# Layer 0's projections: Q's stacked parts placed by on-chip DMA, first half of the sequence first, weight codes joined as nibbles

### What is the reference?

```python
xn = layernorm(x)
# attention: 32 heads of 16, ONE shared K and V head (wkv0 is 512 x 32), ALiBi bias, causal
q = (xn @ Wq).reshape(s, 32, 16);  k, v = split(xn @ Wkv)
out = softmax(q k^T / 4 + slope * (kpos - qpos), causal) v      # then @ Wo
# beside it a dense layer whose weights are codes: 4 bit planes of int32 words, 32 codes a word
idx = sum(((qweight[p] >> j) & 1) << p for p in 0..3)           # 512 x 512 codes, 0..15
y_l = xn @ take_along_axis(lut4, idx).T                         # y_h (8 bits) where |xn| > 64
x = x + attention + where(mask, y_h, y_l) + bias
```

### What was edited?

1. Q's parts are placed by DMA: `sel`, `place_q`, the 192 matmuls and 64 copies are gone. The columns of Wq are reordered while they are split (ScalarE and GpSimd read them with a stride), so that the 128 partitions of a projection are feature by head; one DMA takes a part [128, 512] to 16 rows of `qstack` for 8 heads. Seven DMAs for each of 8 units (`NQ`; 4 groups of 8 heads by 2 blocks), from a ring of four slots (`QRING`). Units are ordered block first: n = 0 to 3 are block 0.
2. TensorE: six tiles turned, K block 0, Q unit 0, the last two tiles turned, Q units 1 to 3, K block 1, V turned, Q units 4 to 7. The first scores wait for K's copies, the last Q unit's first rest (it frees the banks) and, two groups at a time, for `q_placed` of block 0; block 1 is asked for at tile 1.
3. ScalarE's squares move behind K's second block. SP requests the bias before `qaux`, `kaux` and the table, and Wo only after the codes are made.
4. Codes: all four planes are shifted, masked and joined to words of eight nibbles with 10 instructions, and taken out with 10 more, in groups 1 to 5 of tile 0. GpSimd makes the one-hots (128x512) and adds them, 64 of each, half of them before Wo's split, half behind it.
5. The test for rows over the threshold (`flag`) moves behind tile 1's first maxima; loops of 8 groups at the start are written out.

```diff
@@ SP
+            for n in range(NQ):
+                qt, b = n % QT, n // QT
+                for part in range(3):
+                    sp.wait_ge(kq_part[part], q_index(n) + 1)
+                    for r, taken in enumerate(QPARTS):
+                        if taken == part:
+                            sp.dma_start(qstack[HD0 * r:HD0 * (r + 1), 8 * qt:8 * qt + 8, b * BLK:(b + 1) * BLK],
+                                         q_slot(part, n)).then_inc(q_placed[n], 16)
+            def load_wo():
+                sp.wait_ge(idx_ready, 1)
+                sp.dma_start(woraw, ...).then_inc(wo_in, 16)
             for t in range(ST):
                 sp.wait_ge(m_split, 3 * t + 3)
...
                     sp.dma_start(qstack[K_ROWS + i:K_ROWS + i + 1, :, t * P:(t + 1) * P], mrows[:, i, :]).then_inc(m_rows, 16)
+                if t == 0:
+                    load_wo()
@@ TensorE
-            norm.tensor(nc, pe, range(ST))
+            norm.tensor(nc, pe, range(EARLY))
...
+            project_k(0)
             pe.wait_ge(wq_low, DT)
             project_q(0)
+            norm.tensor(nc, pe, range(EARLY, ST))
+            for n in range(1, QT):
+                project_q(n)
+            project_k(1)
...
-            for qt in range(4):
-                if qt < 3:
-                    project_q(qt + 1)
-                place_q(qt)
+            for n in range(QT, NQ):
+                project_q(n)
...
-            all_placed(pe)
-            with pe.Fori(0, HG0) as hg:
+            pe.wait_ge(kq_rest, NB + NQ)
+            pe.wait_ge(v_ready, 1)
+            for hg in range(HG0):
+                if hg % 2 == 0:
+                    pe.wait_ge(q_placed[hg // 2], Q_PLACED)
                 for j in range(4):
                     m_scores(0, hg * 4 + j, j)
@@ all that use a slot
+        def slot_free(eng, n):
+            if n >= QRING:
+                eng.wait_ge(q_placed[n - QRING], Q_PLACED)
@@ VectorE
+            def shift_planes():
...
+                for k in range(4):
+                    bit_op(nc.vector.tensor_scalar(shifted[:, :, k, :], planes, k, None, ALU.logical_shift_right))
+            def mask_planes():
+                flat = bits[:, 0:16 * DT * WORDS]
+                bit_op(nc.vector.tensor_tensor(flat, flat, nibble[:, 0:1].to_broadcast([P, 16 * DT * WORDS]), ALU.bitwise_and))
+            def join_planes():
+                for level in range(1, 4):
+                    bit_op(nc.vector.tensor_scalar(shifted[:, level, :, :], shifted[:, level, :, :], level, None, ALU.logical_shift_left))
+                bit_op(nc.vector.tensor_tensor(shifted[:, 0:2, :, :], shifted[:, 0:2, :, :], shifted[:, 2:4, :, :], ALU.bitwise_or))
+                bit_op(nc.vector.tensor_tensor(shifted[:, 0, :, :], shifted[:, 0, :, :], shifted[:, 1, :, :], ALU.bitwise_or))
+            def take_codes(half):
+                for i in range(4):
+                    bit_op(nc.vector.tensor_scalar(taken[:, :, 4 * i:4 * i + 4].rearrange("p w k -> p k w"), shifted[:, 0, :, :],
+                                                   4 * (4 * half + i), 15, ALU.logical_shift_right, ALU.bitwise_and))
+                bit_op(nc.vector.tensor_copy(idx[:].rearrange("p (w j) -> p w j", j=32)[:, :, 16 * half:16 * half + 16], taken))
@@ GpSimd
+            def codes(c0, c1):
+                for c in range(c0, c1):
+                    for ot in range(DT):
+                        k = DT * c + ot
+                        pool.wait_ge(wl_step, k + 1)
+                        nc.gpsimd.tensor_scalar(onehot[:], idx[:, ot * D:(ot + 1) * D], float(c), lutl[:, ot, c:c + 1],
+                                                ALU.is_equal, ALU.mult).then_inc(hot_made, 1)
+                        pool.wait_ge(hot_made, k + 1)
+                        nc.gpsimd.tensor_tensor(wl[:, ot, :], wl[:, ot, :], onehot[:], ALU.add).then_inc(wl_step, 1)
...
+            codes(0, CODES_L // 2)
             for c in range(DT):
                 pool.wait_ge(wo_high, c + 1)
                 nc.gpsimd.tensor_tensor(wol[:, c, :], woraw[:, c, :], woh[:, c, :].bitcast(F32), ALU.subtract).then_inc(wo_low, 1)
+            codes(CODES_L // 2, CODES_L)
```

More of the change, by code:

```diff
@@ L244, in layer0 @@
             rest = sbe("rest", [P, 2, BLK])
-            parts_sb = [sbe(f"part{i}", [P, 2, S], BF16) for i in range(3)]
-            sel = sbe("sel", [P, 8, 3, AUX], BF16)
+            kparts = [sbe(f"kpart{i}", [P, S], BF16) for i in range(3)]
+            qparts = [sbe(f"qpart{i}", [P, QRING, BLK], BF16) for i in range(3)]
         with ExitStack() as late:
@@ L748, in _ @@
-            dve.wait_ge(qw_in, 16)
-            dve.wait_ge(norm.turned, ST)
-            dve.wait_ge(esq_ready, ST)
-            take_bits(0, range(32))
-            add_plane(0)
-            for b in range(NB):
+            nc.vector.memset(nibble[:, 0:1], 0x1111).then_inc(bit_step, 1)
+            dve.wait_ge(bit_step, 1)
+            nc.vector.tensor_scalar(nibble[:, 1:2], nibble[:, 0:1], 16, None, ALU.logical_shift_left).then_inc(bit_step, 1)
+            dve.wait_ge(bit_step, 2)
+            nc.vector.tensor_tensor(nibble[:, 0:1], nibble[:, 0:1], nibble[:, 1:2], ALU.bitwise_or).then_inc(bit_step, 1)
@@ L754, in _, with k_parts @@
+            def k_parts(b):
                 dve.wait_ge(k_ps, b + 1)
                 cols = slice(b * BLK, (b + 1) * BLK)
[L756 to L763 removed]
@@ L787, in _ @@
-            dve.wait_ge(lut_in, 16)
-            for half in range(2):
-                nc.vector.tensor_copy(lut2[:].rearrange("p c (o i) -> p c o i", i=2)[:, :, :, half], lutl[:].rearrange("p o c -> p c o")).then_inc(lut2_made, 1)
-            dve.wait_ge(lut2_made, 2)
-            def codes(t, hg):
-                n = CODES_AT[t]
-                for i in range(n):
-                    k = hg * n + (HG0 * sum(CODES_AT[:t]) + i)
-                    if not (isinstance(k, int) and k == i):
-                        dve.wait_ge(wl_step, k + (1 if i == 0 else 0))
-                    c = sum(CODES_AT[:t]) + i
-                    part = slice(hg * CUT, (hg + 1) * CUT) if isinstance(hg, int) else bass.ds(hg * CUT, CUT)
-                    entry = slice(hg, hg + 1) if isinstance(hg, int) else bass.ds(hg, 1)
-                    nc.vector.tensor_scalar(onehot[:, i % 2, :], idx[:, part], float(c), lut2[:, c, entry],
-                                            ALU.is_equal, ALU.mult).then_inc(hot_made, 1)
+                n = k_index(b)
@@ new lines, in k_parts @@
+                parts(bank(b), 1.0, n, *(part[:, cols] for part in kparts))
+                for i in range(3):
+                    dve.wait_ge(kq_part[i], n + 1)
+                whole = tri(ST - 1)
+                for lo, hi in ((0, 32), (32, 64), (64, 96), (96, AUX)):
+                    part = KPARTS[lo // HD0]
+                    nc.vector.tensor_copy(kstack[lo:hi, whole + b * BLK:whole + (b + 1) * BLK], kparts[part][lo:hi, cols]).then_inc(k_placed, 1)
+                dve.wait_ge(k_placed, 8 * b + 4)
@@ new lines, in k_parts, with q_parts @@
+                for t in range(4 * b, min(4 * b + 4, ST - 1)):
+                    nc.vector.tensor_copy(kstack[0:AUX, tri(t):tri(t + 1)], kstack[0:AUX, whole:whole + (t + 1) * P]).then_inc(k_placed, 1)
+            def q_parts(n):
+                dve.wait_ge(q_ps, n + 1)
+                slot_free(dve, n)
+                parts(q_bank(n), HD0 ** -0.5, q_index(n), *(q_slot(part, n) for part in range(3)))
+            k_parts(0)
+            for n in range(QT):
+                q_parts(n)
+            k_parts(1)
@@ new lines, in _, with bit_op @@
+            for n in range(QT, NQ):
+                q_parts(n)
+            shifted = bits[:, 0:16 * DT * WORDS].rearrange("p (l k w) -> p l k w", l=4, k=4)
+            taken = bits[:, 16 * DT * WORDS:32 * DT * WORDS].rearrange("p (w j) -> p w j", j=16)
+            bit_count = Count(bit_step)
+            bit_count.n = 3
+            def bit_op(ins):
+                dve.wait_ge(bit_step, bit_count.inc(ins))
+            def shift_planes():
+                dve.wait_ge(qw_in, 16)
+                dve.wait_ge(norm.turned, ST)
+                dve.wait_ge(esq_ready, ST)
+                planes = qw[:, 0:4, :, :].rearrange("p l c w -> p l (c w)")
+                for k in range(4):
+                    bit_op(nc.vector.tensor_scalar(shifted[:, :, k, :], planes, k, None, ALU.logical_shift_right))
@@ L868, in group @@
                     normalise(t, hg)
-                codes(t, hg)
-            for t in range(ST):
+            for hg in range(HG0):
+                group(0, hg)
+                code_steps(hg)
+            for t in range(1, ST):
                 if t == DT:
```

232 lines of the change are left out of this document (83 added, 149 removed).

### Where does the old version spend its time?

The page is one execution under the profiler, slowest core; times in us unless marked ns, Lnnn a source line. Parts: engine busy times, 40 slices in busy tenths (PEclk is TensorE's granted clock), DMA queues, the critical chain, the costliest instruction groups (busy, mean ns, idle before and its releaser), DMA issues. The chain is left out here.

```text
span 1872.5 us, 34346 instructions
## 1 busy us (share of the span) xinstructions
PE 1738.1 (93%) x11175; PEld 1288.9 (69%) x11175; DVE 1219.5 (65%) x2274; ACT 734.8 (39%) x1546; POOL 696.2 (37%) x806
## 2 busy tenths in 40 slices
PE   4988999999978999999999999999999999989998
PEld 3643343333756887887887878878878878767776
DVE  7778888854476666676676676676676576554444
ACT  4424455567014514514515515415425425432211
POOL 3002422115055355354354255255265254132332
PEclk9988999999989999999999999999999999989999
DMA  5000000000020000000001001001001001021101
GB/s 136 1 1 2 2 2 2 2 2 12 1 71 24 18 18 24 18 17 29 13 17 30 12 18 35 7 18 35 6 18 41 1 18 52 1 56 41 34 30 45
DMA packets 30797, 42.45 MB, mean 23 GB/s; under 512 B 11493, under 2 KB 12741, under 8 KB 30645
## 3 DMA queue, kind: packets, MB, share of 16 engines
q1 hardware_dynamic: 30666, 40.55, 7.6%
HBM read 38.25 MB, written 2.10 MB: 22 GB/s over the span
## 5 line engine op out<-in xcount | busy, mean ns | idle before, releaser
L1460 DVE TENSOR_TENSOR ptnl<-ps,ptnh 128x512 fp32r<-128x512 f32 (+1 forms) x320 | 203.8, 637 | 135.7 <-ACT ptnh L1378 130.0
L1378 ACT ACTIVATE ptnh<-ps 128x512 fp32r<-128x512 f32 (+1 forms) x320 | 177.6, 555 | 268.2 <-PE ps L1304 265.0
L69 PE MATMUL ps<-xth,wh 128*128 128x512 f32 (+1 forms) x560 | 224.9, 402 | 5.7 <-POOL wl L1875 4.1
L670 ACT ACTIVATE pt<-ps 128x512 f32<-128x512 f32 x288 | 171.8, 597 | 134.1 <-PE ps L485 83.9
L71 PE MATMUL ps<-xth,wl 128*128 128x512 f32 (+1 forms) x560 | 222.3, 397 | 0.0
L70 PE MATMUL ps<-xtl,wh 128*128 128x512 f32 (+1 forms) x560 | 222.1, 397 | 0.0
L978 POOL TENSOR_TENSOR wl<-wl,onehot 128x256 f32 (+1 forms) x128 | 94.0, 734 | 324.7 <-DVE onehot L802 315.1
L818 DVE TENSOR_REDUCE negm<-ps 128x128 f32 (+14 forms) x256 | 184.1, 753 | 43.4 <-PE ps L463 39.7
L1448 DVE TENSOR_REDUCE negm<-ps 128x1 f32<-128x768 f32 (+3 forms) x224 | 183.5, 819 | 37.4 <-PE ps L1282 34.8
L69 PE MATMUL ps<-ptnh,vh 128*128 128x256 f32 x576 | 183.7, 319 | 10.2 <-DVE ptnl L1460 9.7
L71 PE MATMUL ps<-ptnh,vl 128*128 128x256 f32 x576 | 161.3, 280 | 0.0
(11 more groups left out here) (212 smaller groups left out, 3926.5 us busy)
## 6 DMA issues: line engine op xcount, KB each, us to landing
raw<-in_w SPq DMA_DIRECT2D x48, 256.0 KB, 2.6
raw<-in_wo SPq DMA_DIRECT2D x32, 256.0 KB, 2.5
raw<-in_gate_main SPq DMA_DIRECT2D x10, 256.0 KB, 2.6
raw<-in_up_main SPq DMA_DIRECT2D x10, 256.0 KB, 2.8
raw<-in_down_main SPq DMA_DIRECT2D x10, 256.0 KB, 2.6
resid<-in_x SPq DMA_DIRECT2D x4, 512.0 KB, 5.2
out<-resid SPq DMA_DIRECT2D x8, 256.0 KB, 2.0
wl<-in_wq SPq DMA_DIRECT2D x1, 1024.0 KB, 7.9
```

The source lines that it names most:

```text
L69: pe.matmul(out, lh, rh, start=first, stop=False)
L670: nc.scalar.activation(pt[:, at, :], ps[:, TB[at], :], ACT.Exp).then_inc(exp_done, 1)
L1378: nc.scalar.activation(ptnh[:, i % PT_RING, 0:w], ps[:, b, 0:w], ACT.Copy).then_inc(high_ready, 1)
L1460: nc.vector.tensor_tensor(ptnl[:, i % PT_RING, 0:w], ps[:, b, 0:w], ptnh[:, i % PT_RING, 0:w].bitcast(F32), ALU.subtract).then_inc(low_rea ...
```

### How long did it take before?

| | us |
|---|---|
| median of 3 runs | 1873.23 (1873.21 to 1874.83) |
| the profiled execution | 1874.25 |
| its span | 1872.5 |

### What was expected?

It took TensorE's work on Q, mostly 192 placement matmuls, to delay layer 0's transposed scores. Terms -28.4, +5, -5, -1.5, +1 sum to -28.9; 1874.25 less that and 1.0 gives 1844.4 us; range 1833 to 1858, wider 1813 to 1863.

### Did it help?

Faster: a run takes 0.91% less time than it did.

| us | before | after |
|---|---|---|
| median of the runs | 1873.22 (1872.79 to 1874.83, 4 runs) | 1856.17 (1854.87 to 1859.11, 4 runs) |
| the profiled execution | 1874.25 | 1854.87 |
| its span | 1872.5 | 1853.1 |

The ratio of the times is 0.9909, with a 95% interval from 0.9893 to 0.9925. The change makes the kernel 17 us faster; the forecast was 28.8 us, to 1844.4.

A forecast was written before the change was run, and what follows sets the result against it.

The forecast's parts named there:

- 1. The front: Before the scores: K and Q projected earlier, strided weight copies cost 0, first Q transfer runs from 35.5 us.
- 2. The transfers: Q's 56 DMAs, 1.15 us each, hold the maxima's rows; transposed scores start at 102.0 instead of 130.4: -28.4 us.
- 3. The codes in tile 0: VectorE's 20 code instructions in tile 0, priced at 10 us, less dropped one-hots and idle time: +5 us.
- 4. The one-hots: Tiles 1 to 3: VectorE loses 14 us of one-hots, TensorE is next to bound: -5 us.
- The end: End of layer 0's attention: TensorE's wait for the last code addition and some tile 7 waits go: -1.5 us.
- 5. GpSimd: GpSimd's code steps at 2.2 us each, hidden before tile 4 asks for Wo's split unless over 3.05 us: 0.
- GpSimd late: Rival: a GpSimd step of 3.6 us makes tile 4 wait, 17.6 us more, 1862 us; chance 0.05.
- 6. TensorE's clock: TensorE stands still before tile 0 and has gaps in it, so its clock may be lower: +1 us.

The follow-up runs named there:

- e5: The changed kernel with the same bytes of Q's transfers written into 112 partitions a DMA instead of 16 (transposed scores come out wrong); 1838.5 us, one run.
- e8: e2 with the rows of tile 0's maxima issued on ScalarE's queue instead of SP's; 1838.9 us, ratio 0.9804 to the kernel before.
- e10: e8 with SP issuing a Q transfer only when the third before it has landed, so at most three in flight; 1826.7 us, ratio 0.9753.
- e9: e2 with the one-hots back on VectorE, dealt over the groups as in the kernel before, additions on GpSimd; 1846.1 us, ratio 0.9843.
- e2: The changed kernel with VectorE's code instructions moved from tile 0 to behind Q units 5 to 7, where it waits for ring slots; 1836.4 us, ratio 0.9798.
- e1: The changed kernel with GpSimd splitting Wo after 5 codes instead of 8; 1846.1 us, ratio 0.9848.
- e6: The changed kernel with GpSimd's comparison in other forms for codes from 10 on (comparison alone, f32 input, one product alone; weights come out wrong); 1860.0 us, one run.
- e11: The changed kernel with GpSimd's comparison in other forms for codes from 8 on (constant factor, two products, bf16 or f32; weights come out wrong); 1859.6 us, one run.
- e3: The changed kernel with SP sending the rows of tile 0's maxima ahead of Q's last three units; 1840.6 us, ratio 0.9823.
- e7: The changed kernel with the edits of e2 and e3 together; 1838.0 us, ratio 0.98.
- e4: The changed kernel with the three transfers of each Q unit's second part issued on ScalarE's queue, the other four on SP's; 1850.5 us, ratio 0.987.

### Why was the prediction right and where it was not?

The forecast was 28.9 us off the profiled execution, 19.4 came. The sign and the range held (1856.2 lies 1.8 us inside the narrower one, 1833 to 1858); the size was off by 9.5 us, and by 11.8 for the medians.

**1. The front: right.** The transfers were issued from 35.54 (35.5). The four strided copies took 6.3 us instead of 5.5 and nothing waited for them.

**2. The transfers: right, in mechanism and size.** One stretch of 63.3 us (64.4), 1.13 us each (1.15), end at 100.2 (99.9); scores from 71.8 (71); rows asked for at 83.9 (83); transposed scores at 101.53 (102.0), after 15.8 us of waiting for the rows: -28.9 at that joint against -28.4. The nearest rows, few partitions, gave the price, and e5 shows that the partitions are its cause. What the step didn't see is that the rows' wait was itself avoidable. It was put down to the queue. e8 shows that another queue doesn't help, and e10 that a shorter backlog does.

**3. The codes in tile 0: right in size, and partly by luck.** +5.8 against +5. The 20 instructions kept VectorE busy for 8.9 us. The 10 of the prediction is a slip: its own rates (1.04 ns an element, 0.07 and 0.1 us an instruction) give 11.4 us, and the rate of L154 gives 8.0, not 6. VectorE also dropped seven one-hots (2.45 us) and was idle 0.9 us less than before, not 3. Whether the one-hots dropped brought anything is not shown: e9 prices them at 0.3 us, inside the scatter. TensorE's clock has a part too: without codes tile 0 takes 17.4 us at 1.00 (e2) and 17.9 at 0.91 (e10), and before took 22.05 at 0.84. How much of these 4 us is the clock no run parts.

**4. The one-hots: a term over-sized.** -2.0 in tiles 1 to 3 instead of -5 (e1 against before -2.3, e8 against e9 -3.6). TensorE was busy 91% of those tiles and went to 93% (24.54, 31.40 and 33.41 of the 96.4 us shown), not to the 97% that gave the upper end of 6.5. What VectorE no longer does (9.8 us in tiles 2 and 3, e9 against e2) had for the greater part lain beside TensorE's work. The end was right: the wait of the earlier trace rows is gone, -1.5.

**5. GpSimd: this step failed.** The prediction put the comparison at 0.69 us by L1550, and a step at 2.2 us. It is 2.00 us, and a step 3.45, over the threshold of 3.05 that the step itself had named: 8.1 us at tile 4. This is the rival "GpSimd late", which had a chance of 0.05. Its own formula gives 1844.4 + 32 x (3.45 - 3.05) = 1857.2, and 1856.2 was measured, but that they agree is luck: the formula has a stall of 12.8 us where 8.1 came (tile 4 was due at about 237, not 230, and so covered more), and the other misses fill the rest. The row was of the same instruction name, shape and engine, and another pair of operations (e6, e11): "against it: 2.2 us by two rows" rested on that likeness, and the prediction had said in the same place that a comparison wasn't in the trace. With 28 us of cover and a term without a row, the chance should have been far larger.

**6. TensorE's clock: near in size by luck.** The +1 was for standing still before tile 0 and its gaps. There nothing was lost: from the transposed scores to the first normalise it took 5.7 us (6.0 before), and tile 0's clock was no lower than before (0.88 against the 0.84 of the earlier trace rows). +1.5 came in tiles 4 to 7 (granted 0.97 against 0.98), for which the prediction had nothing.

**What remains.** -2.1 us behind layer 0, where nothing was changed. It is scatter: over the 13 traces of this document that stretch takes 1403.5 to 1408.0 us. The sum of the misses: -0.8 (2), +0.8 (3), +3.0 (4), +8.1 (5), +0.5 (6) and -2.1, which is 9.5.

### To carry to other kernels

A price taken from a row of the same engine, shape and instruction name holds only for the same operations: before work is moved to GpSimd, find a row with its very pair, or carry the dear case with a real chance whenever the cover is finite. A small transfer that is due behind a bulk of slow ones is held by what has already been handed over. A second queue didn't cure that (e8); sending it ahead of part of the bulk did for tile 0 (e3), and moved a wait to the next small transfer (e7); issuing the bulk no more than three transfers ahead cut the wait and kept the bulk's rate (e10). And when an engine is taken off work beside a TensorE that is 91% busy, count the gain by TensorE's idle time.

### What did the runs show of the hardware?

- GpSimd, `tensor_scalar` over 128x512: 0.69 us for two products (0.70 from bf16), 1.49 for a comparison alone, 1.58 for one product alone, 1.92 for a comparison and a constant factor, 2.00 for a comparison and a factor column.
- DMA from SBUF, 16 partitions a transfer: 118 GB/s from one full queue and, from 72 to 85 us of e4, from two as well; 169 from 85 to 94, when transfers of both ran side by side. The same bytes, 112 partitions a transfer, ran at 181 GB/s with a share of 0.59 and no backlog (each landed 2.3 us behind its issue).
- Transfers issued in turn on two queues landed in the order of their issue, all but one pair of 56 (e4).
- The DMA share of a stretch is no measure of its engines' work: the same 16-partition transfers showed 118 GB/s at 1.16 with a deep backlog (after) and 112 GB/s at 0.42 with three in flight (e10). A 1 KB packet took 155 ns in the one and 46 ns in the median of the other, at almost the same rate.
- Packets of a second queue, issued by 88.25 us, ran from 96.5 on, behind transfers that the first had issued by 83.8 (e8).
- Tile 1 of attention, near enough the same work, took 25.0 to 26.1 us at a granted clock of 1.00 and 27.0 to 27.8 at 0.94.
